# Rotation stage: list entries fetched by gathers instead of scattered ahead, the sum Z kept on VectorE, two matrices built on GpSimd

**Profiler page.** One profiled execution on the slowest core, in us unless ns is written; L12 is line 12 of the kernel. 1 busy time (PEld: TensorE's weight loads), 2 busy tenths in 40 slices (PEclk: granted clock), 3 DMA queues, 4 the chain that ended last, 5 costly groups with the idle time before them and its releaser, 6 DMA issues. The chain is left out here.

```text
span 4194.6 us, 58269 instructions
## 1 busy us (share of the span) xinstructions
PE 2761.4 (66%) x13550; PEld 2116.0 (50%) x13551; DVE 2313.7 (55%) x5425; ACT 1597.9 (38%) x3613; POOL 1806.9 (43%) x1951
## 2 busy tenths in 40 slices
PE   1223229999536899999999545776875237777781
PEld 0212129999413566666666334555654125556560
DVE  5001016666453577777777634555556715555567
ACT  0000004444201455555455224555554225555552
POOL 4777760000002244554455025666662046666650
PEclk6556559999768899999999666767777657777765
DMA  2000000000123355555555123444441234444431
GB/s 91 1 1 1 1 1 1 2 1 2 29 58 120 100 157 154 157 155 152 154 156 159 31 83 95 113 113 115 113 112 46 41 106 116 118 119 114 114 91 31
DMA packets 212768, 348.44 MB, mean 83 GB/s; under 512 B 101685, under 2 KB 144078, under 8 KB 212431
## 3 DMA queue, kind: packets, MB, share of 16 engines
q0 software_dynamic: 91904, 245.16, 22.2%
q1 hardware_dynamic: 120783, 102.38, 8.4%
HBM read 321.49 MB, written 27.81 MB: 83 GB/s over the span
## 5 line engine op out<-in xcount | busy, mean ns | idle before, releaser
L1517 POOL DMA_INDIRECT t_rows<-table_h,t_istage x896 | 854.6, 954 | 483.0 <-issue 279.2
L1604 PE MATMUL t_pso<-t_rows,t_hot 125*125 125x272 f32 (+1 forms) x1792 | 671.1, 537 | 89.8 <-DVE t_rows L1643 41.1
L1103 POOL DMA_INDIRECT b_rows<-table_kv,b_istage x448 | 480.5, 1073 | 418.5 <-PE b_pso L1240 295.0
L1604 PEld LDWEIGHTS t_pso<-t_rows,t_hot 125*125 125x125 f32 x1792 | 444.6, 260 | 205.9 <-issue 91.3
L372 POOL DMA_INDIRECT rotation_list<-r_pstage,r_istage x400 | 393.1, 983 | 142.5 <-issue 139.5
L511 ACT COPY r_neu<-r_psn 128x384 f32<-128x384 f32 (+2 forms) x448 | 184.1, 418 | 640.0 <-remote 404.3
L534 PE MATMUL r_psn<-r_neu 128*128 128x128 f32 x768 | 166.0, 300 | 333.3 <-issue 237.0
L1590 PEld LDWEIGHTS t_pss<-node_scores,t_hot_t 125*125 125x125 f32 x1792 | 299.9, 254 | 57.9 <-issue 53.1
L1590 PE MATMUL t_pss<-node_scores,t_hot_t 125*125 x1792 | 301.4, 300 | 39.4 <-issue 23.7
L1165 ACT COPY b_asked<-b_psq 125x512 f32<-125x512 f32 x224 | 131.0, 585 | 501.2 <-PE b_psq L1204 373.7
L534 PEld LDWEIGHTS r_psn<-r_neu 128*128 128x128 f32 x768 | 134.7, 206 | 354.5 <-issue 246.5
(11 more groups left out here) (381 smaller groups left out, 5441.9 us busy)
## 6 DMA issues: line engine op xcount, KB each, us to landing
t_places<-targets SPq DMA_DIRECT2D x56, 488.3 KB
t_rows<-table_h,t_istage POOLq DMA_INDIRECT x896
b_attr<-in_attr_t SPq DMA_DIRECT2D x224, 62.5 KB
b_places<-targets SPq DMA_DIRECT2D x28, 488.3 KB
b_rows<-table_kv,b_istage POOLq DMA_INDIRECT x448
table_h<-d_stage SPq DMA_DIRECT2D x50, 132.8 KB
rotation_list<-r_pstage,r_istage POOLq DMA_INDIRECT x400
rotation_list<-l_pad SPq DMA_DIRECT2D x1, 4806.0 KB, 14.2
```

Of the source, the lines that this page charges most:

```text
L1103: pool.indirect_dma_start(out=rows[:, h, s, :], out_offset=None, in_=table, in_offset=bass.IndirectOffsetOnAxis(ap=istage[:, h, s:s + 1], ...
L1517: pool.indirect_dma_start(out=rows[:, r, s, :], out_offset=None, in_=table, in_offset=bass.IndirectOffsetOnAxis(ap=istage[:, r, s:s + 1], ...
L1604: mm = pe.matmul(ps_o[b % 2][0:P, at:at + mw], hot[:, r, b * G + u, :], rows[0:P, r, b * G + u, 0:mw], start=u % PAIR == 0, stop=u % PAIR ...
```

**Old kernel.**

- median of 3 runs: 4192.02 us
- profiled execution, its own time: 4196.36 us
- its span, mean granted TensorE clock: 4194.6 us, 0.772
- rotation phase: M set up (DVE L478), last copy out of it (DVE L490): 57.43 us, 1071.83 us
- GpSimd DMA_INDIRECT of the scatter (L372): 400, 983 ns each
- PE over the span: 2761.4 us (66%)

**Reference program.**

```python
def step(mat, t):
    i, j, theta = t
    c = jnp.cos(theta)
    s = jnp.sin(theta)
    ri = mat[i]
    rj = mat[j]
    mat = mat.at[i].set(c * ri - s * rj)
    mat = mat.at[j].set(s * ri + c * rj)
    return (mat, None)
mat0 = jnp.eye(ndim, dtype=rots.dtype)
mat, _ = jax.lax.scan(step, mat0, (idx_i, idx_j, rots))   # edge_weight, src, dst
return mat.T
...
x = x + _L0_gnn_ref(h, edge_weight, src, dst)
```

**Patch.**

- The list phase stores each edge's fields in DRAM in one transfer, in the edges' own order, with `PLACE`, the number of its first entry, and beside it a table of the prefix counts of each column of edges. `ends`, the counts at the end of each column, stays on chip.
- In each round every partition finds its entry itself: ScalarE counts with Sign and a sum over `ends` which column holds it, GpSimd gathers that column's prefixes, ScalarE counts in these, and GpSimd gathers the edge's 9 fields. Both are two indirect DMAs a round, two and three rounds ahead. VectorE puts together the entry from the fields.
- The identity products go. TensorE makes L^(2^k) Z into a PSUM bank of its own, only for the columns from 2^k on, and VectorE adds it to Z (`grow`), six times a round, with its work for the next round in between. Of the last power, L^64, only 64 columns are computed; each power keeps a buffer of its own.
- GpSimd builds `gat` and `last` (`shape`), a round ahead.

Removed lines that the kernel above shows are mostly left out.

```diff
...
+                sp.wait_ge(padset, 2)
+                sp.dma_start(prefixes[ET:ET + 1, :], beyond[:]).then_inc(filled, 16)
+                sp.wait_ge(lined, 1)
+                sp.dma_start(prefixes[0:ET, :].rearrange("(k c) p -> c k p", c=TC), tab[:]).then_inc(filled, 16)
+                sp.wait_ge(listed, 1)
+                sp.dma_start(fields.rearrange("(p n) f -> p (n f)", p=P), pay[:].rearrange("p n f -> p (n f)")).then_inc(con["fields_kept"], 16)
...
+            @block.gpsimd
+            def _(pool):
+                STEPS_OF = 3
+                def seek(m, q):
+                    pool_wait(pool, sought, (m + 1) * UB)
+                    pool.tensor_scalar(coli[:, q, :], sums[:, 0, :], 0.5, ET / 2, ALU.mult, ALU.add).then_inc(pl, 1)
+                    pool.tensor_scalar(entry[:, 0, :], entry[:, 0, :], float(UB * FILL), None, ALU.add).then_inc(moved, 1)
+                    pool_wait(pool, pl, m * STEPS_OF + 1)
+                    for u in U:
+                        pool.indirect_dma_start(out=prefix[:, q, u, :], out_offset=None, in_=prefixes,
+                                                in_offset=bass.IndirectOffsetOnAxis(ap=coli[:, q, u:u + 1], axis=0)).then_inc(found[q], 32 // UB)
+                def fetch(m, q):
+                    pool_wait(pool, placed, (m + 1) * UB)
+                    pool.tensor_scalar(rowi[:], sums[:, 1, :], 0.5 * (ET + 1), 0.5 * P * (ET + 1), ALU.mult, ALU.add).then_inc(pl, 1)
+                    pool.tensor_scalar(entry[:, 1, :], entry[:, 1, :], float(UB * FILL), None, ALU.add).then_inc(shifted, 1)
+                    if not (isinstance(m, int) and m < 2):
+                        pool_wait(pool, writes, m - 1)
+                    pool_wait(pool, pl, m * STEPS_OF + 2)
+                    pool.tensor_tensor(at[:, q, :], rowi[:], coli[:, q, :], ALU.add).then_inc(pl, 1)
+                    pool_wait(pool, pl, m * STEPS_OF + 3)
+                    for u in U:
+                        pool.indirect_dma_start(out=got[:, q, u, :], out_offset=None, in_=fields_of,
+                                                in_offset=bass.IndirectOffsetOnAxis(ap=at[:, q, u:u + 1], axis=0)).then_inc(loaded[q], 32 // UB)
+                def shape(m, q):
+                    pool_wait(pool, judged, m + 1)
+                    for u in U:
+                        f = fld[:, q, u, :]
+                        for o in range(2):
+                            pool.tensor_scalar(gat[:, q, u, o, :], iota1[:], f[:, R1 + o:R1 + o + 1], outer[:, q, u, o:o + 1],
+                                               ALU.is_equal, ALU.mult).then_inc(po, 1)
+                    if not (isinstance(m, int) and m < 2):
+                        pool_wait(pool, mset, (m - 1) * UB)
+                    for u in U:
+                        f = fld[:, q, u, :]
+                        pool.tensor_scalar(last[:, q, u, :], iota1[:], f[:, WR:WR + 1], final[:, q, u:u + 1], ALU.is_equal, ALU.mult).then_inc(po, 1)
+                    pool_wait(pool, po, (m + 1) * 3 * UB)
+                    pool.tensor_tensor(gat[:, q, :, 0, :], gat[:, q, :, 0, :], gat[:, q, :, 1, :], ALU.add).then_inc(gated, 1)
                 def body(i):
                     for p in range(2):
...
+                        m = 2 * i + p
+                        fetch(m + 2, p)
+                        seek(m + 3, 1 - p)
+                        shape(m + 1, 1 - p)
+                seek(0, 0)
+                pool.wait_ge(con["fields_kept"], 16)
+                fetch(0, 0)
+                seek(1, 1)
+                fetch(1, 1)
+                seek(2, 0)
+                shape(0, 0)
+                more = count(pool)
+                peeled(pool, more + 1, body)
+                for q in range(2):
+                    pool_wait(pool, loaded[q], more * 32 + 64)
+                pool_wait(pool, found[0], more * 32 + 96)
+                pool_wait(pool, found[1], more * 32 + 64)
...
-                    dve.tensor_tensor(fld[:, p], cur[:, p, :, 0:NEXT], prev[:, p, :, NEXT:2 * NEXT], ALU.add).then_inc(writes, 1)
...
+                    c.then(dve.tensor_tensor(second[:], entry[:, 2, :], got[:, p, :, PLACE], ALU.subtract))
+                    c.up(dve.tensor_scalar(entry[:, 2, :], entry[:, 2, :], float(UB * FILL), None, ALU.add))
+                    c.up(dve.tensor_scalar(first_w[:], second[:], 1.0, side[:, 0:1], ALU.subtract, ALU.mult))
+                    c.up(dve.tensor_scalar(second_w[:], second[:], side[:, 1:2], None, ALU.mult))
+                    c.then(dve.tensor_scalar(reach[:], second[:], -1.0, part[:, 0:1], ALU.mult, ALU.add))
+                    for k, (at_, w) in enumerate(((ALPHA, first_w), (ALPHA2, second_w))):
+                        c.up(dve.tensor_tensor(ways[:, k], got[:, p, :, at_:at_ + 3], w[:].unsqueeze(2).to_broadcast([128, UB, 3]), ALU.mult))
+                    dve.tensor_copy(fld[:, p, :, R1:R2 + 1], got[:, p, :, R1:R2 + 1])
+                    dve.wait_ge(dv, c.base + c.n)
+                    dve.tensor_tensor(fld[:, p, :, ALPHA:WR + 1], ways[:, 0], ways[:, 1], ALU.add).then_inc(writes, 1)
...
+                def nearest(c, p):
                     dve.wait_ge(dv, c.base + c.n)
...
+                    c.then(dve.tensor_reduce(near[:], key[:], AX.X, ALU.max))
+                    dve.scalar_tensor_tensor(outer[:, p], near[:], 0.5, fld[:, p, :, ALPHA:BETA + 1], ALU.is_lt, ALU.mult)
+                    dve.tensor_scalar(final[:, p], later[:], 0.5, None, ALU.is_lt).then_inc(judged, 1)
+                    c.then(dve.tensor_scalar(level_of[:], near[:], 0.5, None, ALU.max))
+                def coefficients(c, p, u):
+                    f = fld[:, p, u, :]
+                    for o in range(2):
+                        c.up(dve.tensor_scalar(lt[:, u, o, :], key[:, u, o, :], level_of[:, u, o:o + 1], f[:, ALPHA + o:ALPHA + o + 1],
+                                               ALU.is_equal, ALU.mult))
+                def close(c, p):
                     dve.wait_ge(dv, c.base + c.n)
...
+                    dve.tensor_tensor(lower[:, p], lt[:, :, 0, :], lt[:, :, 1, :], ALU.add).then_inc(built, 1)
+                def grow(n, k):
+                    dve.wait_ge(zmade, n * (LEVELS - 1) + k)
+                    first = 1 << k
+                    z = Z[:, :, first:128]
+                    dve.tensor_tensor(z, z, ps_z[:, 0:UB * 128].rearrange("p (u c) -> p u c", u=UB)[:, :, first:128], ALU.add).then_inc(zset, 1)
...
-                        dve.tensor_tensor(neu[:, p, :, 0, :], neu[:, p, :, 1, :], ident[:].unsqueeze(1).to_broadcast([128, UB, 128]), ALU.add).then_inc(zset, 1)
-                        references(c, j, q)
+                        dve.tensor_tensor(Z[:], upper[:], ident[:].unsqueeze(1).to_broadcast([128, UB, 128]), ALU.add).then_inc(zset, 1)
+                        masks(c)
+                        references(c, j, q, 0)
+                        grow(n, 1)
+                        references(c, j, q, 1)
+                        grow(n, 2)
+                        nearest(c, q)
                         if started(i, p):
                             add(n - 1, 0)
-                        matrices(c, j, q)
+                        grow(n, 3)
+                        owners(c, q)
+                        grow(n, 4)
+                        coefficients(c, q, 0)
+                        grow(n, 5)
+                        coefficients(c, q, 1)
+                        grow(n, 6)
+                        close(c, q)
                         if started(i, p):
                             for u in range(1, UB):
                                 add(n - 1, u)
-                        lasts(c, j, q)
...
+                def seek(m):
+                    if not (isinstance(m, int) and m == 0):
+                        act.wait_ge(moved, m)
+                    for u in U:
+                        act.activation(upto[:, u, :], ends[:], ACT.Sign, bias=entry[:, 0, u:u + 1], scale=-1.0, accum_out=sums[:, 0, u:u + 1]).then_inc(sought, 1)
+                def fetch(m, i, q):
+                    if not (isinstance(m, int) and m == 0):
+                        act.wait_ge(shifted, m)
+                    act.wait_ge(found[q], i * 32 + 32)
+                    for u in U:
+                        act.activation(beneath[:, u, :], prefix[:, q, u, :], ACT.Sign, bias=entry[:, 1, u:u + 1], scale=-1.0, accum_out=sums[:, 1, u:u + 1]).then_inc(placed, 1)
                 def body(i):
                     for p in range(2):
                         n = 2 * i + p
                         act.wait_ge(uset, n + 1)
                         for u in U:
...
+                            act.copy(upper[:, u, :], ps_w[p][:, 256 + u * 128:384 + u * 128]).then_inc(evac[u], 1)
+                        for k in range(LEVELS - 1):
                             for u in U:
-                                act.wait_ge(level[u], n * LEVELS + k + 1)
```

(133 more changed lines are left out.)

207 lines of the change are left out of this document (51 added, 156 removed).

**Outcome.** Run time went down by 10.5%.

The kernel after takes 3757.71 us, the median of 8 runs (3750.88 to 3765.68), against 4195.07 us (4186.31 to 4205.08, 8 runs): ratio 0.8955, 95% interval [0.8941, 0.897]. The profiled execution has a span of 3756.8 us, 437.8 us less than before. The executions of each kernel here agree within 0.7%, but for one of the four of the kernel without matrices, which took 8239 us and is left out of its ratio, though not of its median.

A forecast was written before the change was run, and what follows sets the result against it. The rotation stage was taken as bound by scatters until 620 us, then by TensorE. First round at 80 us, 31 rounds of 14.6 us and a 23 us tail save 516 us, giving 3676 us; predicted 3685 us, range 3610 to 3800.

The forecast's parts named there:

- this term: Rotation stage, first regime until 620 us: gathers remove the rounds' wait for GpSimd's scatters; called the large term, not sized separately.
- a first round at 80 us: Start of the rotation stage: the first round comes at about 80 us, near 88 us before.
- 31 rounds of 14.6 us: Rotation rounds after the first: an estimated 14.6 us each, against 16 us in the old second regime.
- a tail of 23 us: End of the rotation stage: 23 us after the rounds, ending the stage at 556 us instead of 1072 us.
- GpSimd gets some 11 to 13 us: close, mostly hidden: GpSimd in each round: 4 indirect transfers, seven matrix operations and five small ones, 11 to 13 us, mostly hidden.
- 12.1 us for TensorE: TensorE in each round: dropped products and columns leave about 55 of 128 columns instead of 70, so 12.1 us.
- 10.8 us for VectorE: VectorE in each round: loses gat and last, 3.1 us, gains six sums and small operations; about 10.8 us again.
- The way to the other side: Slower, chance 0.03: rounds wait for two dependent gathers, TensorE at clock 0.55; 33 us a round, 4246 us.

The follow-up runs named there:

- the kernel without matrices: Against the kernel after, gat and last are built for the first round only and used in all rounds; 3728.3 us, ratio 0.8833 [0.8799, 0.8866].

**Why the prediction was right, and where two of its terms were off.**

**The main cause.** The time fell because the rounds no longer wait for a list that is scattered ahead of them. Before, GpSimd issued 400 scatters up to 620 us, one for each column of 125 edges and one every 1.3 us, and only 5 of 32 rounds ran beside them, in 530 us; the other 27 ran at 16 us each. With the list fetched by gathers and the way to compute a round put back as it was before the change, the time is already 0.8977 of the old one [0.895, 0.9004]; with the whole change it is 0.8955 [0.8941, 0.897]. In the traces the 31 steps from the first to the last round went from 960.8 to 499.2 us. The prediction had this term, its place on the path that sets the end, and the direction right, and the range (3610 to 3800 us) held the 3757.71 us.

The predicted sum has the stage end at 556 us: a first round at 80 us, 31 rounds of 14.6 us and a tail of 23 us. It ended at 629 us, 73 us later, though the tail was 1.5 us shorter. (The point of 3685 us lies 9 us above that sum, 3676 us, with no term named for it.)

**The round, said to be 14.6 us, is 16.1 us: 31 x 1.5 = 47 of the 73 us.** The step that failed is "GpSimd gets some 11 to 13 us: close, mostly hidden". Of these the four transfers were 4 x 1.3 us; the rest, 6 to 8 us for seven matrix operations and five small ones, had no row behind it. Two things were missing.

- The size. A matrix of 128 x 256 that VectorE made in 0.41 us takes GpSimd 1.21 to 1.26 us, so that the seven operations are 8.8 us, and with four gathers and their lookups the sequence is 15.9 us. That is what a round takes at full clock, 15.95 us. With two more of these operations the round became 18.57 us, 2.5 us longer: nothing of it is hidden. The Trainium skill ("GPSIMD Engine Reference", Elementwise — side-by-side cycle accounting) has about 1 cycle an element for VectorE and about 2.6 for GpSimd in an addition of two inputs. The traces agree with the direction and give a factor of 3.1 for the matrix, which has one tensor as input, and of 1.9 for the sum of `gat`, which has two (1.27 against 0.68 us).
- What GpSimd's work does to VectorE. With `last` moved back to VectorE, GpSimd had 2.2 us of slack a round and the round still took 16.15 us, 15.6 to 15.9 us where TensorE's granted clock was 1.00. VectorE's operations with all inputs in SBUF were drawn out beside GpSimd's, a mask to 0.70 us on average instead of 0.35, and VectorE was busy as long in a round as with all seven matrix operations on it (13.9 and 14.0 us). Operations with an input in PSUM kept their time (345 ns). The Trainium skill ("SBUF — State Buffer", Who interferes with whom) explains this by a pair of ports that both engines use under an exclusive lock, taken by VectorE for two inputs in SBUF or a 2-port mode. The traces agree in that the operations that grew have all inputs in SBUF, and those with an input in PSUM did not grow (nor did the maximum over `key`, 0.68 us, which has one input); that it is a lock, no run here shows by itself.

With nobody building the two matrices a round takes 14.64 us, so 14.6 us was right for the work of the other engines, lookups and gathers included. In part that is luck: 14.6 us was an estimate and not a sum, and beside it stood 12.1 us for TensorE, which was busy 13.4 us a round, and 10.8 us for VectorE, which was busy 11.2 us with no matrices beside it.

All in all the matrices on GpSimd bring nothing: with both built by VectorE a round takes 15.73 us, against 16.1 us. The new way to form Z and the narrower products do gain, 16.55 to 15.73 us a round with the matrices on VectorE in both, about 25 us in all. The prediction had put more on this, TensorE's need falling from 15.4 us; but VectorE, at 89% busy there, is the likely next limit.

**The start, said to be 80 us, is 108.3 us: 28 us, the rest.** The prediction gives no reason for 80 us, a little less than the 88 us of before. But the two stores of the list now stand ahead of the loads of `x` and two weights in SyncE's queue, SyncE then stays 38.6 us in one issue, and the barrier of the list phase waits for it until 82 us. With the loads issued first, the barrier came at 44 us, the first round started at 74.6 us and the ratio was 0.8873 [0.8858, 0.8888].

**The way to the other side did not come.** Rounds of 33 us would have needed each round to wait for both gathers. They are issued two and three rounds ahead, and VectorE waited 0.8 us a round for them. TensorE's granted clock was 0.97 from 300 to 600 us at 87% busy; the starved rounds before had 0.55.

**What stays open.** How GpSimd's sequence, the drawn-out operations and the clock share the 1.5 us. In the changed kernel VectorE's operations are 0.9 us a round longer and the wait for the gathers is 0.8 us, but they are not independent, and no run took one away without the other. And the clock was 1.00 from 300 to 560 us in the three kernels where GpSimd builds no matrices in the rounds, 0.97 in the changed kernel and 0.92 with two more operations on GpSimd; what lowers it, no run here shows.

**What to carry to other kernels.**

When the trace shows an engine that issues work for 500 us while the others idle, look there first: removing that wait alone was worth some 430 us, and every refinement of the loop body together under 30. Before work is moved to an idle engine, price it at that engine's own rate and add up all that this engine does in one pass of the loop, gaps included; here 3.1 us of VectorE's time became 8.8 us of GpSimd's. Look also at what an issue queue does at a barrier: issuing three loads ahead of two stores instead of behind them was worth 34 us.

**What was not expected of the hardware.**

- GpSimd's comparison and product over 256 columns a partition took 1.26 us (VectorE's 0.41 us), and its sum of two tensors, 512 columns a partition, 1.27 us (0.68 us); operations on 2 columns took 0.2 us. Issuing an indirect DMA took 0.94 to 1.05 us in the round shown, with gaps of 0.3 to 0.8 us ahead of it.
- VectorE's masks of 0.35 us grew to 0.70 us on average where they fell beside GpSimd's work on `gat` (`last` on VectorE), and the second of the two shown ended only 0.14 us after GpSimd's sum. Beside GpSimd's issues of gathers, without any matrix on GpSimd, `gat` on VectorE took 0.50 us instead of 0.41.
- SyncE sat 38.6 us in issuing a load of 256 KB behind one of 3125 KB, and a barrier waited for SyncE, though neither phase reads the data.
- Matrix operations on GpSimd went with a lower granted clock of TensorE (0.97 and 0.92 against 1.00). At 0.90 a round took 16.6 us instead of 15.95, and 17.5 us instead of 15.6 with `last` on VectorE.
